# Transformer megakernel on one core: order of the first loads, place of the zeroing stores, and how semaphores are cleared between stages

### What does this kernel compute?

```python
x = x + L0_xattn(layernorm(x), ctx, ...)      # stage L0x: cross attention, 16 heads
x = x + L0_ffn(layernorm(x), ...)             # stage L0f: ternary weights, int8 activations
x = x + L1_xattn(layernorm(x), ctx, ...)      # stage L1x: slot attention, 3 rounds of a GRU cell
x = x + L1_ffn(layernorm(x), ...)             # stage L1f: int8 feed-forward
x = x + L2_xattn(layernorm(x), ctx, ...)      # stage L2x: cross attention
x = x + L2_ffn(layernorm(x), ...)             # stage L2f: 6 layers of windowed self-attention + GLU
x = x + L3_xattn(layernorm(x), ctx, ...)      # stage L3x: cross attention
x = x + L3_ffn(layernorm(x), ...)             # stage L3f: mixture of 64 experts, top 8
# cross attention: q = xn @ wq + bq; k, v from ctx; softmax(q k / 4) v @ wo + bo
# the experts' results are added up per token row (moe_sums, which has to start at zero)
```

### What does the change do?

- The first block loads only the first half of x, the context, the masks and the identity, and waits for none of them. The second half of x and the expert gate are loaded in the L0x block, behind that block's own weights. Each reader waits for a semaphore of its own load.
- The cast of the identity to bf16 moves from VectorE in the first block to GpSimd in the L0x block.
- The zeroing stores move to the second block of the slot stage (L1x), where SyncE had nothing to do.
- The block of clears after each stage is gone. SyncE clears the semaphores of the stage before in the first block of the next one, behind that block's loads, with one instruction for each range of consecutive numbers. Those of the last stage aren't cleared.

```diff
@@ stage_load @@
     with nc.Block() as block:
         @block.sync
         def _(sp):
-            for b in range(B):
-                sp.dma_start(k.X[...b...], io["xT"]...).then_inc(loaded, 16)
-            sp.dma_start(k.ident[:, :], io["ident"]).then_inc(loaded, 16)
-            sp.dma_start(k.xmask[:, :], io["xmask"]).then_inc(loaded, 16)
-            sp.dma_start(k.ctxT[:, :, :], ...).then_inc(loaded, 16)
-            sp.dma_start(k.gate[:, :, :], ...).then_inc(loaded, 16)
-            sp.wait_ge(cleared, 1)
-            sp.dma_start(k.moe_rows[T:T + PADS, :], k.none[:, :]).then_inc(k.moe_zeroed, 16)
-            for x in range(2):
-                sp.dma_start(k.moe_sums[x]..., k.none[:, 0:D]...).then_inc(k.moe_zeroed, 16)
-            sp.wait_ge(loaded, 96)
+            load_x(sp, 0)
+            sp.dma_start(k.ctxT[:, :, :], ...).then_inc(k.small_loaded, 16)
+            sp.dma_start(k.xmask[:, :], io["xmask"]).then_inc(k.small_loaded, 16)
+            sp.dma_start(k.ident[:, :], io["ident"]).then_inc(k.small_loaded, 16)
...
-        @block.vector
-        def _(dve):
-            dve.wait_ge(loaded, 96)
-            dve.tensor_copy(k.identb[:, :], k.ident[:, :]).then_inc(made, 1)
@@ stage_layernorm @@
+            @block.sync
+            def _(sp):
+                if beside:
                     beside.load(sp)
+                k.clear_stage_before(sp)
@@ stage_xattn @@
                 for w in ("bq", "bk", "bv", "bo"):
                     sp.dma_start(bias[w][:, :], io[pre + w]).then_inc(s.weights, 16)
+                if at_start:
+                    k.load_later(sp)          # second half of x, then the gate
+                k.clear_stage_before(sp)
                 if beside:
                     beside[0](sp)             # weights of the next stage
...
+                if at_start:
+                    pool.wait_ge(k.small_loaded, 48)
...
+                if at_start:
+                    pool.tensor_copy(k.identb[:, :], k.ident[:, :]).then_inc(k.identb_made, 1)
...
+                        if at_start and of % 2 == 0:
+                            pe.wait_ge(k.x_loaded[of // 2], 16)
@@ stage_slots, second block @@
+            @block.sync
+            def _(sp):
+                k.zero_expert_rows(sp)
@@ build @@
-                with nc.Block() as block:
-                    @block.sync
-                    def _(sp):
-                        for used in own:
-                            sp.sem_clear(used)
+        def clear_stage_before(engine):
+            numbers = sorted(used.num for used in uncleared)
+            uncleared.clear()
+            for i, n in enumerate(numbers):
+                if i == 0 or numbers[i - 1] != n - 1:
+                    lowest = n
+                if i == len(numbers) - 1 or numbers[i + 1] != n + 1:
+                    engine.sem_clear(range(lowest, n + 1))
```

More of the change, by code:

```diff
@@ L80, in stage_load, with load_x, load_later, zero_expert_rows @@
     k.ln.aff = sem("ln_affine")
-    loaded, made, cleared = sem("start_loaded"), sem("start_made"), sem("start_cleared")
+    k.x_loaded = [sem(f"start_x{b}_loaded") for b in range(B)]
+    k.small_loaded, k.gate_loaded, k.identb_made = sem("start_small_loaded"), sem("start_gate_loaded"), sem("start_identb_made")
+    def load_x(sp, b):
+        sp.dma_start(k.X[:, :, b * SEQ + 1:b * SEQ + 1 + L],
+                     io["xT"].rearrange("(c p) t -> p c t", p=P)[:, :, b * L:(b + 1) * L]).then_inc(k.x_loaded[b], 16)
+    def load_later(sp):
+        load_x(sp, 1)
+        sp.dma_start(k.gate[:, :, :], io["L3f_gate"].rearrange("(c p) n -> p c n", p=P)).then_inc(k.gate_loaded, 16)
+    def zero_expert_rows(sp):
+        sp.dma_start(k.moe_rows[T:T + PADS, :], k.none[:, :]).then_inc(k.moe_zeroed, 16)
+        for x in range(2):
+            sp.dma_start(k.moe_sums[x].rearrange("(p r) d -> p r d", p=P),
+                         k.none[:, 0:D].unsqueeze(1).to_broadcast([P, 2 * (T + PADS) // P, D])).then_inc(k.moe_zeroed, 16)
+    k.load_later, k.zero_expert_rows = load_later, zero_expert_rows
     with nc.Block() as block:
@@ L84, in _ @@
         def _(sp):
-            for b in range(B):
-                sp.dma_start(k.X[:, :, b * SEQ + 1:b * SEQ + 1 + L],
-                             io["xT"].rearrange("(c p) t -> p c t", p=P)[:, :, b * L:(b + 1) * L]).then_inc(loaded, 16)
-            sp.dma_start(k.ident[:, :], io["ident"]).then_inc(loaded, 16)
-            sp.dma_start(k.xmask[:, :], io["xmask"]).then_inc(loaded, 16)
-            sp.dma_start(k.ctxT[:, :, :], io["ctxT"].rearrange("(c p) m -> p c m", p=P)).then_inc(loaded, 16)
-            sp.dma_start(k.gate[:, :, :], io["L3f_gate"].rearrange("(c p) n -> p c n", p=P)).then_inc(loaded, 16)
-            sp.wait_ge(cleared, 1)
-            sp.dma_start(k.moe_rows[T:T + PADS, :], k.none[:, :]).then_inc(k.moe_zeroed, 16)
-            for x in range(2):
-                sp.dma_start(k.moe_sums[x].rearrange("(p r) d -> p r d", p=P),
-                             k.none[:, 0:D].unsqueeze(1).to_broadcast([P, 2 * (T + PADS) // P, D])).then_inc(k.moe_zeroed, 16)
-            sp.wait_ge(loaded, 96)
+            load_x(sp, 0)
+            sp.dma_start(k.ctxT[:, :, :], io["ctxT"].rearrange("(c p) m -> p c m", p=P)).then_inc(k.small_loaded, 16)
+            sp.dma_start(k.xmask[:, :], io["xmask"]).then_inc(k.small_loaded, 16)
+            sp.dma_start(k.ident[:, :], io["ident"]).then_inc(k.small_loaded, 16)
         @block.gpsimd
         def _(pool):
-            pool.memset(k.none[:, :], 0.0).then_inc(cleared, 1)
+            pool.memset(k.none[:, :], 0.0)
             pool.memset(k.X[:, :, 0:SEQ + 1:SEQ], 0.0)
@@ L133, in stage_layernorm @@
         with nc.Block() as block:
-            if beside:
-                @block.sync
-                def _(sp):
+            @block.sync
+            def _(sp):
+                if beside:
                     beside.load(sp)
+                k.clear_stage_before(sp)
             @block.gpsimd
@@ L226, in stage_xattn @@
     PS = k.PS
+    at_start = pre == "L0x_"
     s = Names()
@@ L389, in attend @@
                             pe.wait_ge(s.zeros, 1)
+                            if at_start:
+                                pe.wait_ge(k.identb_made, 1)
                             pe.wait_ge(s.ones_column, 1)
@@ L412, in _ @@
                 pe.wait_ge(s.weights, loads)
+                if at_start:
+                    pe.wait_ge(k.small_loaded, 48)
                 for c in range(KD):
@@ L521, in centre @@
                 def centre(g):
+                    if at_start and g % 2 == 0:
+                        dve.wait_ge(k.x_loaded[g // 2], 16)
                     dve.wait_ge(s.bank7_filled, bank7.index(("mean", g, 0)) + 1)
@@ L532, in keys @@
                     dve.wait_ge(s.weights, loads)
+                    if at_start:
+                        dve.wait_ge(k.small_loaded, 48)
                     dve.wait_ge(s.ctx_psum, 1)
@@ L2434, in down @@
                     mm.then_inc(s.y_psum, 1)
+                pe.wait_ge(k.gate_loaded, 16)
                 for n in range(NT):
@@ L2770, in build @@
         stage_load(nc, k, io)
-        for name in STAGES:
[L2772 to L2795, removed]
-                with nc.Block() as block:
-                    @block.sync
-                    def _(sp):
-                        for used in own:
-                            sp.sem_clear(used)
@@ new lines, in build, with stage_sem @@
+        held, uncleared = [], []
+        def clear_stage_before(engine):
[6 more added lines that the diff above has]
+                    engine.sem_clear(range(lowest, n + 1))
+        k.clear_stage_before = clear_stage_before
+        for name in STAGES:
+            of_stage, own = ctx.enter_context(ExitStack()), []
+            def stage_sem(name, of_stage=of_stage, own=own):
+                own.append(of_stage.enter_context(nc.semaphore(f"{name}_{len(own)}_{uid()}")))
+                return own[-1]
+            k.sem = stage_sem
+            if name in ("L0f", "L1x", "L3f"):
+                stage_layernorm(nc, k, k.X)
+            if name in ("L0x", "L2x", "L3x"):
+                stage_xattn(nc, k, io, name + "_", bitnet_weights(k, io) if name == "L0x" else None)
+            elif name == "L0f":
+                stage_bitnet_ffn(nc, k, io)
+            elif name == "L1x":
+                weights = int8_weights(k, io)
+                stage_slots(nc, k, io, weights[0:3])
+            elif name == "L1f":
+                stage_int8_ffn(nc, k, io, weights[3])
+            elif name == "L2f":
+                stage_local_transformer(nc, k, io)
+            else:
+                stage_moe(nc, k, io, out)
+            for stage in held:
+                stage.close()
+            held = [of_stage]
+            uncleared += own
```

### What does the profiler show before the change?

The page is one execution under the profiler, slowest core; times in us unless marked ns, Lnnn a source line. Parts: engine busy times, 40 slices in busy tenths (PEclk is TensorE's granted clock), DMA queues, the critical chain, the costliest instruction groups (busy, mean ns, idle before and its releaser), DMA issues. The chain is left out here.

```text
span 4186.5 us, 67530 instructions
## 1 busy us (share of the span) xinstructions
PE 3797.7 (91%) x26131; PEld 2088.1 (50%) x26131; DVE 2319.6 (55%) x3258; ACT 2080.0 (50%) x3718; POOL 1679.4 (40%) x1620
## 2 busy tenths in 40 slices
PE   6868985979999999999999999999999999998755
PEld 4433333646644565446654566446654466545423
DVE  3573555568832786248742677238852588324533
ACT  2554443557732676337743577327753377424411
POOL 0530312067720776127730577117741377200045
PEclk9998997999999999999999999999999999998877
DMA  4001000021110111101120111101101011100396
GB/s 151 1 1 43 0 0 11 2 94 29 31 67 4 34 29 25 62 20 29 32 74 0 30 32 31 62 16 28 29 20 63 25 29 30 49 0 11 96 290 193
DMA packets 95675, 185.65 MB, mean 44 GB/s; under 512 B 14088, under 2 KB 46592, under 8 KB 94336
## 3 DMA queue, kind: packets, MB, share of 16 engines
q1 hardware_dynamic: 87152, 169.28, 13.5%
q0 software_dynamic: 6144, 9.44, 1.2%
q10 hardware_dynamic: 2064, 2.62, 0.2%
HBM read 112.45 MB, written 20.09 MB: 32 GB/s over the span
## 5 line engine op out<-in xcount | busy, mean ns | idle before, releaser
L1712 PE MATMUL PS<-locw,X 128*128 128x512 f32 x2304 | 1057.7, 595 | 9.0 <-DVE locm L1936 9.0
L1999 POOL TENSOR_TENSOR locm<-locm 128x512 f32<-128x512 f32 x384 | 489.2, 1274 | 542.4 <-DVE locm L1936 542.4
L1712 PEld LDWEIGHTS PS<-locw,X 128*128 128x128 f32 x2304 | 409.8, 191 | 403.7 <-issue 328.0
L2009 POOL TENSOR_TENSOR locm<-locm,locrn 128x512 f32<-128x512 f32 x384 | 393.0, 1045 | 367.1 <-ACT locrn L1833 367.1
L1934 DVE TENSOR_TENSOR locm<-PS,loctab 128x512 f32<-128x512 f32 x384 | 265.5, 691 | 328.6 <-ACT locsq L1823 328.1
L2124 PE MATMUL PS<-locxn,locw 128*128 128x512 f32 x960 | 427.2, 602 | 19.9 <-DVE loch L2247 19.9
L2016 POOL TENSOR_TENSOR locpr<-locpr,locrs 128x512 f32<-128x512 f32 x384 | 391.7, 1041 | 130.0 <-DVE locrs L1963 114.0
L1867 ACT ACTIVATE locva<-PS 128x512 f32<-128x512 f32 x192 | 115.1, 599 | 427.8 <-issue 389.5
L2124 PEld LDWEIGHTS PS<-locxn,locw 128*128 128x128 f32 x960 | 182.8, 192 | 261.5 <-issue 231.7
L2247 DVE SCALAR_TENSOR_TENSOR loch<-PS,locvec,locgl 128x512 f32<-128x512 f32 x144 | 106.8, 749 | 353.7 <-PE PS L2124 264.2
L1936 DVE TENSOR_TENSOR locm<-PS,loctab 128x512 f32<-128x512 f32 x384 | 261.2, 680 | 0.0
(11 more groups left out here) (330 smaller groups left out, 6473.6 us busy)
## 6 DMA issues: line engine op xcount, KB each, us to landing
locve<-locva SPq DMA_DIRECT2D x372, 128.0 KB, 2.3
locw<-in_L2f_wqkv SPq DMA_DIRECT2D x36, 512.0 KB, 9.3
BIG<-in_L3f_gu SPq DMA_DIRECT2D x16, 768.0 KB, 8.7
moe_sums<-none SPq DMA_DIRECT2D x2, 4352.0 KB, 23.6
locw<-in_L2f_w SPq DMA_DIRECT2D x6, 1386.0 KB
BIG<-moe_sums SPq DMA_DIRECT2D x16, 512.0 KB, 9.7
moewp<-in_L3f_gu SPq DMA_DIRECT2D x10, 768.0 KB, 16.3
loctab<-in_L2f_tabs SPq DMA_DIRECT2D x6, 1024.0 KB, 12.3
```

Of the source, the lines that this page charges most:

```text
L1712: mm = pe.matmul(PS[:, o % 2, :], k.X[:, j, at - j:at - j + P], W[:, j, col:col + G], start=j == 0, stop=j == KD - 1)
L1999: pool.tensor_tensor(M1[:, j, :], M1[:, j, :], M2[:, x, :], ALU.add).then_inc(s.paired, 1)
L2009: pool.tensor_tensor(heads(M1[:, j, :]), heads(M1[:, j, :]), RN[:, i, x, :].unsqueeze(2).to_broadcast([P, 8, HD]), ALU.mult).then_inc(s.re ...
```

### How long did it take before?

| | value |
|---|---|
| time, median of 3 runs | 4170.01 us (4161.97 to 4177.0) |
| span of the profiled execution, first to last instruction | 4186.5 us |
| TensorE matmul busy | 3797.7 us (91%) |
| VectorE busy | 2319.6 us (55%) |
| ScalarE busy | 2080.0 us (50%) |
| GpSimd busy | 1679.4 us (40%) |
| moved by DMA | 185.65 MB, mean 44 GB/s |
| mean granted TensorE clock | 0.957 of full |

### Faster or slower?

Faster: a run takes 1.2% less time than it did.

The changed kernel took 4123.36 us (median of 4 runs, 4120.14 to 4128.43) beside 4172.19 for the kernel before (4 runs, 4161.97 to 4177.0). The ratio is 0.9881, with a 95% interval of 0.9865 to 0.9898: 49 us less, where 36 were forecast. The profiled execution of the change has a span of 4118.3 us; its own time is 4120.14.

A forecast was written before the change was run, and what follows sets the result against it. The prediction took SyncE's queue and the block ends, not TensorE's arithmetic, to bound the kernel where the change acts; 21 us at the start and about 15 at the ends made 36: 4170 becomes 4134 us, range 4119 to 4149.

The forecast's parts named there:

- The queue of the first loads: Kernel start: zeroing stores delay the first block and weights; first query projection moves from 40.5 to near 19, saving 21 us.
- The zeroing costs nothing in its new place: Slot stage: zeroing goes beside a stage of some 300 us that leaves the queue idle, and costs nothing.
- The ends of the stages: Stage boundaries and kernel end: 2.0 us at the slot stage, 3.8 at L2f, five at 1.3, 3 at the end; about 15.
- plain crossing of blocks: From the last issue of the first block to the first of the next: 0.65 us.
- the five others: The five further boundaries besides the end of the slot stage and of L2f: estimated at 1.3 us each.
- the clock at the start: Kernel start: the clock is granted by activity, which could shrink the gain; no size given.

The follow-up runs named there:

- the start part alone: The changed kernel, but with clears as before in a block after each stage; reordered loads, own waits and moved stores kept: 4155.68 us, ratio 0.9945.
- the clears alone: The kernel before with only the clears changed: by range in the next stage's first block, none at the end: 4156.31 us, ratio 0.9944.
- the three traces with both parts of the change: The changed kernel, 4123.36 us; the same unaltered again, 4126.97; and it with range clears in a block of their own after each stage, 4135.43.
- in the five others: The kernel before, 4172.19 us; and it with only stores moved, 4158.74, whole start changed, 4155.68, range clears, 4156.31, or TensorE's idle filled, 4181.71.

### Why was the prediction right in direction and short in size?

The main cause of the measured gain of 49 us (4172.19 to 4123.36) is two steady pieces of nearly equal size: 20.7 us at the start, 17.3 of them because two stores of 4352 KB no longer stand in the queue ahead of the first weights, and 19.0 us at the ends of the stages, where semaphores are no longer cleared one by one while all engines wait. With the start part alone the kernel took 4155.68 us beside 4178.11, with the clears alone 4156.31. (A gap is the time from the last instruction of a stage to the first of GpSimd in the next.)

- **The queue of the first loads.** The prediction said that the zeroing stores hold up the first block and then the weights, and put the first query projection of stage L0x at 19 us, 21 earlier. It started at 19.60, 20.7 earlier. With the stores moved alone it started at 23.01, which gives them 17.3 of the 20.7. Right, in mechanism and size.
- **The zeroing costs nothing in its new place.** They are issued from 306.11 to 315.29 us beside the slot stage, and with them moved alone that stage took 302.4 us beside 301.6 in the kernel before. Right.
- **The ends of the stages.** The prediction subtracted a plain crossing of blocks from each gap between stages and called the rest the cost of the clears. It took this crossing as 0.65 us from the end of the first block, where SyncE had just finished a long issue, and summed to 15 us. In the changed kernel a crossing between stages is 0.3 us, so every boundary gave more: 2.3 at the slot stage instead of 2.0, 4.2 at L2f instead of 3.8, 8.8 at the five others instead of 6.5, and 3.7 at the end instead of 3: 19.0. The mechanism was right; the term that was mis-sized is the crossing, and with it the five boundaries for which no row had been read. With range clears in a block of their own the seven gaps fell from 17.4 to 5.0 us: the clears one by one are the cost, the extra block is a small part.
- **What was left out.** The forecast held no term for the slot stage beyond its gap. The stage took 297.4, 293.4 and 297.2 us in the three traces with both parts of the change, and 299.5 to 302.4 in the five others. In those five, an instruction of VectorE over 77 x 77 elements, which TensorE waits for, is held for 6.8 to 7.2 us behind one of GpSimd; in the three it takes 0.26 us, and a later one lasts 3.87 us instead of 0.75. Which of the two happens is a matter of 0.1 us: VectorE's began from 0.02 us ahead to 0.32 behind GpSimd's in the five, and 0.06 to 0.09 ahead in the three. Beside that GpSimd instruction and the next one, VectorE is held for 8.8 us in sum in the kernel before (7.08 instead of 0.26, 2.68 instead of 0.69) and for 3.5 in the changed one (3.87 instead of 0.75, 1.03 instead of 0.69): 5.3 us less, where the stage is 4.2 shorter. That hold is shown; that its going brings the difference between the two groups is only argued, as no run moved it by itself. The second trace of the changed kernel has the same holds and is 4.0 us shorter still, so another cause, which these runs don't show, has a part in it.
- **The clock.** The prediction named the clock at the start as something that could shrink the gain. It did not: from the first query projection on, the same work of L0x took 137.5 us before, with TensorE at 1.2 GHz for about 21 us, and 128.2 after, with about 3. But a second trace of the changed kernel had about 14 us of it, and took 133.1. With TensorE's idle time ahead of this stretch filled with 12.4 us of unused products, neither the stretch (again about 21 us) nor the time (4181.71 beside 4178.11) changed. What sets its length is open. The two profiled spans differ by 68 us where the medians differ by 49: beside the 39.7 us of the two steady pieces stand 9.2 in L0x, 7.4 in L2x, 4.2 in L2f, 4.2 in the slot stage, 2.5 in L3x and 1.9 in L3f, less 0.9 in the two other stages. In L0x this goes with the clock; in the others no run separates the clock from other causes.

The steady pieces make 39.7 us of the 49, and the slot stage, against its 301.6 us of before, 4 to 8. What remains, 1 to 5 us, lies within the intervals of the ratios (0.9865 to 0.9898 and 0.9868 to 0.9905), and is less than L2f (2919.4 to 2927.0) and L3f (246.4 to 255.0) differ between traces in which they run the same code; it can't be assigned. The time of 4123 lay inside the range of 4119 to 4149, towards its lower end: the term of the stages' ends was 4 us too small, the slot stage had none, and that the rest fell the same way is not explained by anything in the forecast.

### What carries over to other kernels?

A store that nobody needs for a long time still costs if it stands ahead of the first loads on their queue, twice even: once in the block that issues it and once in the issue of the next load. So look at the duration of the first issue behind a large transfer. Work done by one engine in a block of its own is paid by all engines: count the instructions between the last useful one of a stage and the first of the next, and read each boundary's gap instead of carrying one over. Where two profiled spans are compared, compare the stretches that the change can't touch as well, since in this kernel they differ by several microseconds each: one stage of some 250 us, with the same code, took from 246.4 to 255.0.

### What did the runs show of the hardware that was not expected?

- The issue of one load of 256 KB took 11.23 us behind two stores of 4352 KB on the same queue, and 0.37 us without them: SyncE itself is held, not only the transfer. The Trainium skill, page "DMA: Bandwidth & Descriptors", section "Queues, rings and completion order", says that on each DMA engine descriptors are consumed in the order of the ring; the trace agrees in that the first stage's weights, which were issued behind the stores, were waited for until 38.05 us.
- Clearing semaphores one by one costs about 0.07 us each with all engines waiting: the gap is 1.73 us behind a stage with 21 of them and 4.48 behind one with 61, so (4.48 - 1.73) / 40. Cleared by range in a block of their own, the same two gaps are 0.64 and 0.82 us.
- VectorE can be held for the whole of a GpSimd instruction: 0.26 us of work took 7.08 where it began 0.07 us behind, and in five traces it ended 0.05 us behind GpSimd's. Begun 0.06 us ahead it took 0.26; begun 0.02 us ahead, in one trace, it was held for 7.17 all the same.
- TensorE's granted clock fell from 2.4 to 1.2 GHz in the midst of a stretch without idle, for about 3 to 21 us, in every trace of the first stage; it fell also where 12.4 us of matmuls had been put into the idle time ahead.
